# Attention output per head in a bank of the projection, ahead of the turned maxima

### Which function is being tuned?

```python
s = jnp.einsum('bthd,bshd->bhts', q, k) * scale
logits = DEG * jnp.log(jnp.abs(s) + 1e-30) + log_G[:, :, :, None] - log_G[:, :, None, :]
logits = jnp.where(mask, logits, -jnp.inf)
m = jax.lax.stop_gradient(jnp.max(logits, axis=-1, keepdims=True))
a = jnp.exp(logits - m)
...
num = jnp.einsum('bhts,bshd->bthd', a, v)
den = jnp.sum(a, axis=-1).transpose(0, 2, 1)
y = num / (den[..., None] + 1e-06)
mu = jnp.mean(y, axis=-1, keepdims=True)
var = jnp.mean((y - mu) ** 2, axis=-1, keepdims=True)
y = (y - mu) / jnp.sqrt(var + 1e-09) * ln_w
return y.reshape(B, T, hq * d) @ w_proj
```

### Which lines change?

The output of each head is formed by itself: four matmuls of one head in the first bank of `p_ps`, two iterations later, between turning y and turning the maxima. Its addition to the stream stands on VectorE between finding the maxima and reading the turned ones; there are 64 additions where there were 32. The matmuls wait until the copies of q and k (`k_ready`) of the next head are made, and a projection waits for the addition before it. The values no longer wait for an addition.

```diff
+        out_ps = p_ps[:, 0:2, :].rearrange("p t w -> p (t w)")
...
-                def add_group(h):
-                    c["group_ready"].wait(dve, h // OUT_GROUP + 1)
+                def add_output(h):
+                    c["output_ready"].wait(dve, h + 1)
                     rows = net.x[:, h // KV * TB:(h // KV + 1) * TB, :]
-                    c["added"].wait(dve, h // OUT_GROUP)
-                    c["added"].by(dve.tensor_tensor(rows, rows, o_ps[:, :].rearrange("p (t d) -> p t d", t=TB), ALU.add))
+                    c["added"].wait(dve, h)
+                    c["added"].by(dve.tensor_tensor(rows, rows, out_ps.rearrange("p (t d) -> p t d", t=TB), ALU.add))
...
                     weigh(h, "y")
                     weigh(h, "z")
-                    if group_at(h) is not None:
-                        add_group(group_at(h))
                     if h >= 1:
                         sum_squares(h - 1)
                     if h + 1 < heads:
                         rope(h + 1)
                     largest(h)
+                    if h >= 2:
+                        add_output(h - 2)
                     read_top(h)
...
                 def keep_y(h):
                     c["y_turned"].wait(act, h + 1)
-                    c["group_ready"].wait(act, (h - 4) // OUT_GROUP + 1)
+                    c["output_ready"].wait(act, h - 3)
...
                 def project(h):
                     b, g = divmod(h, KV)
                     c["k_ready"].wait(pe, h)
+                    c["added"].wait(pe, h - 3)
...
                     c["y_raw"].wait(pe, h)
-                    c["added"].wait(pe, groups_before(h))
...
-                def output_group(first, h):
-
-                    c["y_copied"].wait(pe, first + OUT_GROUP)
-                    c["y_raw"].wait(pe, h)
-                    for k in range(OUT_GROUP):
-                        for t in range(TB):
-                            last = pe.matmul(o_ps[:, t * P:(t + 1) * P], y_t[(first + k) % 4][:, t * P:(t + 1) * P],
-                                             w_proj[:, (first + k) % KV, :], start=k == 0 and t == 0,
-                                             stop=k == OUT_GROUP - 1, skip_group_check=True)
-                    c["group_ready"].by(last)
+                def output(h):
+
+                    c["y_copied"].wait(pe, h + 1)
+                    c["k_ready"].wait(pe, min(h + 4, heads))
+                    c["added"].wait(pe, h)
+                    for t in range(TB):
+                        last = pe.matmul(out_ps[:, t * P:(t + 1) * P], y_t[h % 4][:, t * P:(t + 1) * P],
+                                         w_proj[:, h % KV, :], start=True, stop=True, skip_group_check=True)
+                    c["output_ready"].by(last)
...
                     score(h, "y")
                     score(h, "z")
-                    if group_at(h) is not None:
-                        output_group(group_at(h), h)
...
                     if h >= 1:
                         turn_y(h - 1)
+                    if h >= 2:
+                        output(h - 2)
                     turn_top(h)
                     if h + 1 < heads:
                         score(h + 1, "x")
                 turn_y(heads - 1)
-                output_group(heads - OUT_GROUP, heads)
+                output(heads - 2)
+                output(heads - 1)
```

More of the change, by code:

```diff
@@ L67 @@
 SCORE_W = 2 * S + 2 * P
-OUT_GROUP = 2
 SCORE_PARTS = {"x": (0, S, (0,)), "y": (S, S, (1, 3)), "z": (2 * S, 2 * P, (2,))}
@@ L1273, in attend @@
     heads = B * KV
[L1275 to L1282, removed]
     with ExitStack() as ctx:
@@ L1362, in attend @@
                  "topped_step topped top_turned top_read valued o_copied o_turned den_step den_ready y_raw y_squared sq_summed "
-                 "eps_added rstd_ready y_ready y_turned y_copied group_ready added")
+                 "eps_added rstd_ready y_ready y_turned y_copied output_ready added")
         c = {n: Tally(net.sem(f"pa_{n}", ctx)) for n in names.split()}
@@ L1453, in _ @@
                 sum_squares(heads - 1)
-                add_group(heads - OUT_GROUP)
+                add_output(heads - 2)
+                add_output(heads - 1)
             @block.gpsimd
```

### Where does the old version spend its time?

The page is one execution under the profiler, slowest core; times in us unless marked ns, Lnnn a source line. Parts: engine busy times, 40 slices in busy tenths (PEclk is TensorE's granted clock), DMA queues, the critical chain, the costliest instruction groups (busy, mean ns, idle before and its releaser), DMA issues. The chain is left out here.

```text
span 2122.5 us, 31433 instructions
## 1 busy us (share of the span) xinstructions
PE 1432.5 (67%) x9624; PEld 1081.2 (51%) x9624; DVE 1356.9 (64%) x2766; ACT 1032.5 (49%) x2581; POOL 705.6 (33%) x709
## 2 busy tenths in 40 slices
PE   2199637933994023933688888888888888874590
PEld 2099613433993023923355555555555555544590
DVE  3855357557553256523488888888888888864641
ACT  2266425341662051613366666666666666643360
POOL 0088376002874702541022222222222222220425
PEclk9599858975997555965699999999999999995795
DMA  5022411010221110312000000000000000001122
GB/s 187 1 68 73 136 44 30 1 45 20 70 73 46 53 31 23 75 45 61 0 1 1 1 1 1 1 1 1 1 1 1 1 1 1 1 1 40 46 56 79
DMA packets 72493, 70.04 MB, mean 33 GB/s; under 512 B 12385, under 2 KB 63601, under 8 KB 72081
## 3 DMA queue, kind: packets, MB, share of 16 engines
q1 hardware_dynamic: 58736, 31.35, 5.2%
q0 software_dynamic: 13312, 27.29, 5.1%
q10 hardware_dynamic: 288, 9.47, 1.1%
HBM read 42.90 MB, written 25.17 MB: 32 GB/s over the span
## 5 line engine op out<-in xcount | busy, mean ns | idle before, releaser
L618 POOL DMA_INDIRECT m_xg<-xn_rows,m_row_of x224 | 257.7, 1150 | 252.1 <-POOLq L179 107.8
L661 ACT ACTIVATE m_hid<-m_h_ps,m_wb 128x128 f32<-128x128 f32 x896 | 255.7, 369 | 134.3 <-PE m_h_ps L687 133.5
L635 DVE COPY m_wb<-l_experts 128x1156 f32 x224 | 186.7, 834 | 169.5 <-DVE m_ys L647 151.6
L1483 ACT ACTIVATE pa_a<-pa_a 128x1024 f32<-128x1024 f32 (+1 forms) x192 | 168.6, 909 | 212.3 <-DVE pa_a L1388 212.3
L687 PE MATMUL m_h_ps<-m_xg_t,m_wb 128*128 128x128 f32 x1792 | 243.6, 280 | 0.5
L695 PE MATMUL m_y_ps<-m_wb,m_hid 128*128 128x128 f32 x1792 | 238.1, 276 | 1.4 <-ACT m_hid L661 1.4
L1462 POOL TENSOR_TENSOR pa_y_rstd<-pa_sq_sum,pa_head_eps 128x8 f32<-128x8 f32 x64 | 13.5, 211 | 664.6 <-DVE pa_sq_sum L1428 664.6
L687 PEld LDWEIGHTS m_h_ps<-m_xg_t,m_wb 128*128 128x128 f32 x1792 | 224.2, 197 | 1.9 <-issue 1.9
L695 PEld LDWEIGHTS m_y_ps<-m_wb,m_hid 128*128 128x128 f32 x1792 | 219.3, 193 | 2.1 <-ACT m_hid L661 2.1
L1605 PE MATMUL pa_s_ps<-pa_q_t,pa_k_t 64*128 64x512 f32 (+3 forms) x1024 | 191.4, 470 | 23.2 <-DVE pa_top_row L1408 21.9
L1388 DVE SCALAR_TENSOR_TENSOR pa_a<-pa_s_ps,pa_decay 128x1024 f32<-128x1024 f32 (+1 forms) x192 | 193.7, 1036 | 8.2 <-PE pa_s_ps L1605 8.2
(11 more groups left out here) (248 smaller groups left out, 2880.9 us busy)
## 6 DMA issues: line engine op xcount, KB each, us to landing
y_slots<-m_ys SPq DMA_DIRECT2D x224, 64.0 KB, 1.5
l_experts<-in_l_experts_dram ACTq DMA_DIRECT2D x2, 4624.0 KB, 14.7
xn_rows<-m_xn SPq DMA_DIRECT2D x32, 256.0 KB, 2.3
m_xg<-xn_rows,m_row_of POOLq DMA_INDIRECT x224, 3.0
m_yl<-y_slots,m_slot_of POOLq DMA_INDIRECT x128, 2.5
out_dram<-stream SPq DMA_DIRECT2D x1, 2048.0 KB, 8.7
mb_yl<-y_slots,m_slot_of POOLq DMA_INDIRECT x64, 2.5
pa_w_group<-in_w_group_dram SPq DMA_DIRECT2D x1, 768.0 KB, 5.8
```

What stands on the lines that cost most here:

```text
L618: pool.indirect_dma_start(xg[j % R][:, :], None, net.xn_rows, bass.IndirectOffsetOnAxis(ap=row_of[:, j:j + 1], axis=0)).then_inc(gathered[ ...
L635: c["w_ready"].by(dve.tensor_copy(wb[j % W_RING][:, :], flat(experts.weights[:, bass.ds(e, 1), :])))
L661: last = act.activation(hid[j % 2][:, k, :], h_ps[j % 2][:, k, :], ACT.Gelu, bias=wb[j % W_RING][:, B1_AT + k:B1_AT + k + 1])
L1483: c[f"squared_{part}"].by(act.activation(cols, cols, ACT.Square))
```

### How fast was the old version?

| what | value |
|---|---|
| measured time, median of 3 | 2123.14 us (2122.81 to 2125.15) |
| the profiled execution's own time | 2124.23 us |
| span in the trace | 2122.5 us |
| granted TensorE clock, mean | 0.848 |
| busy: PE / PEld / DVE / ACT / POOL | 1432.5 / 1081.2 / 1356.9 / 1032.5 / 705.6 us |

### Faster or slower?

About level: a run takes 0.14% more time than it did.

| what | before | after |
|---|---|---|
| measured time, median | 2124.25 us (2119.9 to 2126.0, 20 executions) | 2126.57 us (2125.55 to 2128.59, 20 executions) |
| ratio to before | 1 | 1.0014, 95% interval 1.0007 to 1.002 |
| span in the trace | 2122.5 us | 2125.9 us |
| first to last denominator | 1061.99 to 1900.36: 838.37 us | 1062.77 to 1903.92: 841.15 us |
| VectorE busy, whole program | 1356.9 us | 1382.9 us |

The kernel is slower by 0.14%; the medians differ by 2.32 us. The before column holds later executions as well as the first three. The spans of the two traces differ by 3.4 us, and the loop itself grew by 841.15 - 838.37 = 2.78 us, so the loop accounts for most of it.

The account below looks back on a forecast made before the run. The attention loop was taken as bound by the chain through VectorE, with TensorE and ScalarE handing over; -1.52 + 1.56 = +0.04 us a pair, times 32, about +1 us, counted as nothing: likeliest 2123 us, range 2113 to 2134.

Parts of the forecast that it names:

- forecast of no change: Whole kernel: the work moves from one place on the chain to another; within 0.2% had chance 0.38.
- The step that the old place costs 1.52 us a pair: Group's matmuls between scores and next projection, its addition holding VectorE: 1.52 us a pair, which the change gives back.
- The step that the new place costs nearly as much: One head's output between turning y and the maxima: only about 0.15 us fits TensorE's gap; a pair loses 1.56 us.
- the loss of each iteration: Output matmuls before turning the maxima: 0.93 us of weight loads less 0.15 in the gap, 0.78 us per iteration.
- The count: Attention loop over 64 heads: the net per pair was multiplied by 32 pairs.
- its +0.04 x 32: Attention loop: -1.52 + 1.56 = +0.04 us a pair, times 32, about +1 us, taken as nothing.
- The step that the doubled additions stay off the chain: VectorE: twice as many additions, 0.69 us each, run while it waits for the maxima to be turned.
- The strongest case for slower: Addition ends after the maxima are turned, or k copies come 0.2 us later: 13 us, 2136 us; slower had chance 0.32.
- The opposite case: On TensorE, matmuls flow into the transposes at less than 0.93 us: some 6 us back; faster had chance 0.30.

### Why the forecast of no change missed a small loss

The main cause: one head's output costs on average 0.80 us in 62 iterations where it now stands, 49.4 us in all, and the place that it left had cost on average 1.50 us in 31 iterations, 46.6 us. Both are measured against the loop with all output work left out, 791.76 us. The difference is the 2.8 us that the loop grew, and the kernel is slower by 0.14%. It costs anything at all because of one wait: the matmuls wait for the copies of k, which end only 0.15 us before the maxima are ready. With a wait for the copy of q alone, and nothing else altered, the kernel took 2078.11 us, 2.2% less than before, and its loop 793.19 us.

The step that the old place costs 1.52 us a pair, read from two steps of 14.11 and 12.59 us, was right. With all output work left out nearly every step was 12.57 to 12.59 us, and the loop was shorter than that of before by 1.50 us a group.

The step that the new place costs nearly as much was right in its mechanism. The forecast said that the wait for the k copies leaves only 0.15 us of the work in TensorE's idle time; in the trace after, the loads start at 1405.80, 0.09 us before the maxima are ready at 1405.89, and a transpose starts some 0.06 us after they are.

The term that failed is the loss of each iteration. The forecast put it at half of the 1.86 us of weight loads of a group (two heads), less the 0.15 us that fall into idle time: 0.93 - 0.15 = 0.78 us. It measured 0.80: from the moment the maxima were ready to their reading took 1407.88 - 1405.89 = 1.99 us, against 1432.21 - 1431.02 = 1.19 us before, where the reading was this line:

```profile
1432.21 1.23 DVE L1408 TENSOR_REDUCE pa_top_row<-pa_s_ps 128x8 f32<-128x1024 f32 x1 [1.19 <-PE pa_s_ps L1629]
```

Half of the group's loads was not quite the right size for two reasons. The transposes could follow 0.89 us after the first load (1406.69 - 1405.80), less than 0.93. But behind other matmuls they took 1.19 us from their first load to the reading of the maxima (1407.88 - 1406.69), where they took 1.13 us after an idle stretch (1432.21 - 1431.08), 0.06 us less; why is not shown. So 0.89 + 0.06 - 0.15 = 0.80.

The count is not what failed. The sum went by 32 pairs; in the loop there are 62 outputs and 31 groups, since the first two iterations have no output and the last group comes after the loop, and with the forecast's own terms 62 x 0.78 - 31 x 1.52 gives +1.2 us, as its +0.04 x 32 does. With 0.80 in place of 0.78 it gives 62 x 0.80 - 31 x 1.52 = +2.5 us, close to the 2.8 us measured; the rest was not traced. The forecast took its +1 us for nothing. Two terms near 50 us were subtracted, and 0.02 us in one of them made a loss that the measurement tells from none (0.07% to 0.2%). The time, 2126.57 us against a forecast of 2123, stayed within 2113 to 2134, and within the 0.2% either way that the forecast held likeliest.

The step that the doubled additions stay off the chain, because they run while VectorE waits for the maxima to be turned, was right. VectorE's busy time grew by 26 us, and with the additions left out the kernel took 2126.84 us, no less than with them, and its loop 844.13 us against 841.15. The addition ends 0.19 us before the maxima can be read (1407.69 against 1407.88).

The strongest case for slower, an addition that ends after the transposes or k copies that come 0.2 us later, did not occur: the copies ended 0.15 us before the maxima were ready, against 0.14 before the change. The opposite case, matmuls that flow into the transposes in less than 0.93 us, did occur with 0.89, but the 0.06 us that the transposes took longer outweighed it.

The forecast named the wait for the copies of k and gave as its reason that the bank holds the turned q; it did not ask whether the wait fits the bank. The matmuls write the first bank of the two, where q was turned; k lies in the second. The copy of q ends at 1404.66, 1.08 us before the copies of k at 1405.74. The Trainium skill, "PSUM — Partial Sum Buffer", section "PSUM bank collisions raise a hardware error", says that accesses of two engines are to be guarded by semaphores by the bank (with the partition quadrant), not by address. The run with the wait for q alone agrees, in that TensorE wrote the first bank from 1409.11 while ScalarE read the second from 1408.91 for its usual 1.18 us.

### What carries over to other kernels?

Work that is moved into an engine's idle time gains only what fits between the moment its wait is released and the moment the next work on the chain is ready; read both moments from the timeline before counting the gap as free. Where two values lie in two banks of one tile, wait for the bank that is overwritten, not for the last reader of the tile: here that one wait was worth 48 us. When a sum is the small difference of two large terms, count how often each really occurs, and widen the chances rather than call it even.

### What did the runs show of the hardware that was not expected?

GpSimd and VectorE slow each other where their operations overlap, and the change altered which ones do. The rows show this as overlap; no run takes one of the two away. Before, in a group iteration the product of y with its factor on GpSimd (1.04 us) fell on the sum of q and k on VectorE, which took 1.62 us, and the first maximum took 0.94 us. In the other iterations the product took 1.55 us, the sum 0.96 us and the first maximum 1.80 us. In the steady run of the loop after, the iterations are of the second kind. The lines of VectorE and GpSimd, first of a group iteration before, then after:

```profile
1441.16 1.04 POOL L1469 TENSOR_TENSOR pa_y<-pa_y,pa_y_rstd 128x512 f32<-128x512 f32 x1
1441.39 1.62 DVE L1378 TENSOR_TENSOR pa_qk<-pa_rope_a,pa_rope_b 128x768 f32<-128x768 f32 x1
1442.94 0.94 DVE L1398 TENSOR_TENSOR pa_top<-pa_a 128x768 f32<-128x768 f32 x1
```

```profile
1415.34 0.96 DVE L1369 TENSOR_TENSOR pa_qk<-pa_rope_a,pa_rope_b 128x768 f32<-128x768 f32 x1
1415.65 1.55 POOL L1461 TENSOR_TENSOR pa_y<-pa_y,pa_y_rstd 128x512 f32<-128x512 f32 x1
1416.22 1.80 DVE L1389 TENSOR_TENSOR pa_top<-pa_a 128x768 f32<-128x768 f32 x1
```

VectorE needs 0.96 + 1.80 = 2.76 us for the two where a group iteration of before needed 1.62 + 0.94 = 2.56 us. By these rows the group's delay of VectorE was partly paid back, by 0.20 us, which the 1.52 us between the two kinds of iteration already hold. The Trainium skill, "SBUF — State Buffer", section "SBUF: two separate sides", says that GpSimd and VectorE share a pair of ports that one instruction holds until it ends, the other waiting, for instance when VectorE's instruction reads two inputs from SBUF and GpSimd's reads SBUF too. The rows agree: both operations of VectorE take two inputs, the product ended 0.90 us after the sum (1416.30 to 1417.20), and the first maximum 0.82 us after the product (1417.20 to 1418.02), each a little less than it took where it did not start behind the other (1.04 and 0.94 us).
